# AdaLN transformer block: the fourth mask block sum moved directly behind the third row set, orders around it changed, and three transposes one product further down

### Which function is being tuned?

```python
x = L0_attn_data                       # 2 x 512 x 512, float32
mod = (_silu(L0_c) @ L0_wmod).reshape(L0_c.shape[0], 6, 1, -1)
sa, ca, ga, sb, cb, gb = (mod[:, 0], mod[:, 1], mod[:, 2], mod[:, 3], mod[:, 4], mod[:, 5])
ga = (2 * (ga >= 0) - 1) * jnp.maximum(jnp.abs(ga), 0.25)
gb = (2 * (gb >= 0) - 1) * jnp.maximum(jnp.abs(gb), 0.25)
h = _layernorm(x, axis=-1) * (1 + ca) + sa
x = x + ga * _L0_attn_ref(h, L0_attn_weight, L0_attn_mask)
h = _layernorm(x, axis=-1) * (1 + cb) + sb
x = x + gb * _L0_ffn_ref(h, L0_ffn_Wg, L0_ffn_Wu, L0_ffn_Wd, L0_ffn_ag, L0_ffn_au, L0_ffn_ad)
# attn: 512x512 weight, 32x32 blocks whose mask sums to 0 are dropped, out = h @ w_masked.T
# ffn:  (silu(h @ Wg.T * ag) * (h @ Wu.T * au)) @ Wd.T * ad, 1376 inner features
```

### What was edited?

The fourth `mask_blocks` now stands directly behind `rows_third` in TensorE's order, into bank 7 instead of 6 and without its wait for the third copy of rows; `columns(2)`, which writes the same bank, now waits for all four `keep_blocks`. VectorE does `sum_mask(3)` and `keep_blocks(3)` ahead of `mod_columns(2)`, and the last `keep_in_place` behind the gate's sums. ScalarE copies the third rows before two block moves and not one, modulates tile 5 before it issues three small loads, and one weight check moves from before the feed-forward loop into its first step. VectorE's first transposes are interleaved with `gate_linear` differently. In batch 1's linear layer transposes 8, 9 and 10 stand one product later.

```diff
-BLK_BANK = [7, 6, 7, 6]
+BLK_BANK = [7, 6, 7, 7]
-CHECKS_AT = {0: 1, 1: 1, 2: 1, 3: 1, 4: 1, 5: 1}
+CHECKS_AT = {0: 2, 1: 1, 2: 1, 3: 1, 4: 1, 5: 1}
...
             move_first(act, BY_SYNC + 2)
+            copy_rows(2)
             move_first(act, BY_SYNC + 3)
-            copy_rows(2)
             move_first(act, BY_SYNC + 4)
             modulate(3)
             copy_gate(0, bank[6])
             modulate(4)
             store_first_gate(act)
+            modulate(5)
             act.dma_start(scal[:, 0:C - 1, :], scales).then_inc(d_small, 16)
             act.dma_start(adc[:, :], down_scale).then_inc(d_small, 16)
             act.dma_start(scal[0:FT, C - 1, :], scales_tail).then_inc(d_small, 16)
-            modulate(5)
...
             round_gu(0)
-            check_chunk(next(check_at))
             check_chunk(next(check_at))
...
             normalise(1)
-            for j in range(GRP):
-                keep_in_place(j)
+            keep_in_place(0)
+            keep_in_place(1)
+            keep_in_place(2)
             sum_mask(3)
+            keep_blocks(3)
             mod_columns(2)
-            keep_blocks(3)
             gate_sums()
             guard_first_gate()
+            keep_in_place(3)
             transpose_first(0)
-            for t in range(TT):
-                gate_linear(0, t)
+            gate_linear(0, 0)
+            gate_linear(0, 1)
             transpose_first(1)
+            gate_linear(0, 2)
+            gate_linear(0, 3)
             transpose_first(2)
             transpose_first(3)
...
-                    pe.wait_ge(keep_ok, [1, 1, 3][n])
+                    pe.wait_ge(keep_ok, [1, 1, KT][n])
...
-                if k % 2:
-                    pe.wait_ge(rows_copied, 2 if k == 1 else 3)
+                if k == 1:
+                    pe.wait_ge(rows_copied, 2)
...
-                (2, 1): [rows_third],
-                (2, 2): [lambda: columns(2), lambda: mask_blocks(3)],
+                (2, 1): [rows_third, lambda: mask_blocks(3)],
+                (2, 2): [lambda: columns(2)],
...
-                    if (k, t) == (1, 3):
+                    if (k, t) == (2, 0):
                         transposes(8)
                         transposes(9)
-                    if (k, t) == (2, 0):
+                    if (k, t) == (2, 1):
                         transposes(10)
```

### What did one profiled run look like?

How to read it: one execution, slowest core, us unless ns; L and a number is a source line. 1 busy time by engine, 2 the same in 40 slices (tenths; PEclk the granted TensorE clock), 3 DMA queues, 4 the chain that set the end, 5 groups by cost and what they waited for, 6 DMA issues and landing times.

```text
span 172.0 us, 2493 instructions
## 1 busy us (share of the span) xinstructions
PE 166.2 (97%) x856; PEld 127.6 (74%) x856; DVE 111.6 (65%) x229; ACT 80.9 (47%) x113; POOL 30.1 (17%) x38
## 2 busy tenths in 40 slices
PE   6999998999999999999999999999999999999992
PEld 6955554456478878888888888888888888888881
DVE  6968966995646999878685594457444412443584
ACT  3034024558799965785446634355233543252200
POOL 1324402940177410001000000009300000000000
PEclk9999999999999999999999999999999999999999
DMA  5999987999999402430000003002300000000015
GB/s 169 378 405 399 406 227 205 394 354 404 408 412 389 124 4 59 97 92 0 6 0 4 0 4 110 13 4 107 143 0 4 0 4 4 2 0 4 0 67 183
DMA packets 12774, 24.00 MB, mean 140 GB/s; under 512 B 3056, under 2 KB 5360, under 8 KB 12368
## 3 DMA queue, kind: packets, MB, share of 16 engines
q1 hardware_dynamic: 11040, 22.03, 35.6%
q10 hardware_dynamic: 1712, 1.66, 3.1%
HBM read 19.74 MB, written 2.11 MB: 127 GB/s over the span
## 4 chain that ended last, share of the span: by engine, by line
PE 90%; DMA 4%; SPq 2%; DVE 2%; POOL 1%; issue 0%; POOLq 0%
PE bank L995 47%; PE bank L1065 20%; PE bank L978 16%; DMA modw<-in_mod_ln 4%; PE bank L886 3%; PE bank L1051 2%; PE bank L957 2%; SPq L286 1%; POOL awork L375 1%; SPq L292 1%; DVE xt L876 0%; DVE xn L793 0%; DVE xt L867 0%; DVE xn L873 0%; PE bank L1127 0%
## 5 line engine op out<-in xcount | busy, mean ns | idle before, releaser
L995 PE MATMUL bank<-ht,whi_gu 128*128 128x512 f32 x352 | 83.6, 391 | 0.0
L995 PEld LDWEIGHTS bank<-ht,whi_gu 128*128 128x128 f32 x352 | 65.6, 188 | 13.9 <-issue 0.7
L774 DVE SCALAR_TENSOR_TENSOR awork<-bank,scal,awork 128x512 f32<-128x512 f32 x22 | 16.5, 750 | 44.0 <-PE bank L995 40.4
L1065 PE MATMUL bank<-whi_dn,in_split 128*128 128x512 f32 x148 | 37.0, 389 | 0.0
L538 ACT ACTIVATE awork<-bank,scal 128x512 f32<-128x512 f32 x22 | 15.2, 689 | 44.9 <-PE bank L995 44.9
L1065 PEld LDWEIGHTS bank<-whi_dn,in_split 128*128 128x128 f32 x148 | 27.8, 188 | 5.8
L978 PE MATMUL bank<-awork,wffn 128*128 128x512 f32 x64 | 30.4, 603 | 0.8 <-POOL awork L375 0.6
L480 ACT ACTIVATE whi_gu<-wffn 128x1024 fp32r<-128x1024 f32 x22 | 23.3, 1059 | 6.6 <-PE bank L995 6.6
L978 PEld LDWEIGHTS bank<-awork,wffn 128*128 128x128 f32 x64 | 11.0, 190 | 11.3 <-issue 9.5
L473 ACT ACTIVATE junk<-wffn 128x1536 uint8<-128x1536 uint16 x11 | 16.2, 1477 | 1.3 <-DMA wffn<-in_w_down 1.2
L783 DVE TENSOR_TENSOR in_split<-awork,in_split 128x512 fp32r<-128x512 f32 x21 | 15.5, 739 | 0.7
(11 more groups left out here) (80 smaller groups left out, 117.7 us busy)
## 6 DMA issues: line engine op xcount, KB each, us to landing
wffn<-in_w_gu SPq DMA_DIRECT2D x10, 512.0 KB, 9.1
modw<-in_mod_ln SPq DMA_DIRECT2D x6, 512.0 KB, 6.5
wffn<-in_w_down SPq DMA_DIRECT2D x10, 256.0 KB, 10.5
xt<-in_x SPq DMA_DIRECT2D x8, 256.0 KB, 5.6
modw<-in_mod_gate SPq DMA_DIRECT2D x2, 1024.0 KB, 13.1
maskt<-in_att_mask SPq DMA_DIRECT2D x4, 256.0 KB, 7.7
awork<-in_att_w SPq DMA_DIRECT2D x4, 256.0 KB, 7.7
modw<-in_mod_ln SPq DMA_DIRECT2D x1, 1024.0 KB, 6.8
```

The lines of the kernel that those rows point to most:

```text
L774: dve.scalar_tensor_tensor(inner[:, s % 2, :], bank[gu_bank(s, 1)][:, :], scal[:, c, 1:2], silu_g[:, s % 2, :], ALU.mult, ALU.mult).then_i ...
L995: return pe.matmul(bank[gu_bank(s, u)][:, :], w, h, start=(k == 0 and part == 0), stop=(k == KT - 1 and part == 1))
L1065: last = pe.matmul(bank[4 + t][:, :], h, w, start=(c == 0 and part == 0), stop=(c == C - 1 and part == 1))
```

### What were the times without the change?

| | before |
|---|---|
| time, median of 3 runs | 174.51 us (174.18 to 174.6) |
| the profiled execution's time | 173.73 us |
| its span | 172.0 us |
| TensorE busy (PE) | 166.2 us, 97% |
| VectorE busy (DVE) | 111.6 us, 65% |
| ScalarE busy (ACT) | 80.9 us, 47% |
| GpSimd busy (POOL) | 30.1 us, 17% |
| TensorE on the chain that ended last | 90% |

### What happened to the run time?

The edit hardly moved the run time (-0.42%).

The changed kernel takes 173.79 us (median of 8 runs, 173.49 to 174.27) beside 174.47 us for the kernel before in the same comparison (8 runs, 174.18 to 175.12). The ratio is 0.9958, with a 95% interval of 0.9941 to 0.9975: faster by 0.42%, some 0.7 us, and clear of noise.

The account below looks back on a forecast made before the run. TensorE was taken to set the time: 0.61 us of closed wait less up to 0.1 gives 0.5 to 0.6 us off 174.51, so 173.95 us, range 173.5 to 174.6; faster by over 0.3% got 0.54.

Parts of the forecast that it names:

- Main cause: Ahead of the fourth weight tile's first product: TensorE's 0.61 us wait for GpSimd's masking goes, with half a microsecond of room.
- One term: ScalarE's modulation of the fourth weight tile, now also hanging on the comparison, could replace the closed wait: up to 0.1 us.
- The step that failed: Batch 1's linear layer: transposes 8 wait for VectorE's rows, costing most of the 0.6 us lead unless put one product later.
- The other side: Later block moves and gate copy delay batch 1's tiles or feed-forward input; TensorE waits 1 us more, 175.0 us; slower: 0.06.

### Why the time came out as predicted, and which step did not hold

**Main cause, as forecast.** TensorE was the bottleneck and stood idle for 0.61 us ahead of the fourth weight tile's first product, waiting for GpSimd's masking, because the block sum that the masking hangs on stood behind one product and the turning of the rows. Directly behind the row set it lets the masking start 0.68 us after that set ends and not 1.65 us after. The stretch from the third row set to the first feed-forward product went from 26.10 to 25.47 us, and the kernel from 174.47 to 173.79 us. With only the sum moved the stretch is 25.60 us and the kernel takes 173.86 us, beside 174.31 for the kernel before in the same comparison; with only the sum put back it is 26.10 us and 174.41 us. That isolates it.

**The sizes.** 0.5 to 0.6 us was forecast and the traces give 0.63, the medians 0.68; 173.95 us was forecast and 173.79 measured, well inside the range. One term was too small: up to 0.1 us was allowed for ScalarE's modulation of the same tile taking over as the last wait, and it took 0.22 us (the four matmuls of two products took 1.94 us in the chain, where four of 0.43 us need 1.72). The block sum in front of the turned rows pushes that chain back: the modulation began 1.47 us after the end of the row set before and with the sum put back (25.21 - 23.74, 25.43 - 23.96), and begins 1.69 us after with the change (26.44 - 24.75). From the kernel before:

```profile
25.21 0.46 ACT L458 ACTIVATE wffn<-bank,modc 128x128 f32<-128x128 f32 x1 [1.02 <-DVE modc L648]
```

That the size came out so near is in part luck, because a term on the other side was left out: the wait had also cost a restart. The product behind it took 1.10 us for two matmuls, where a pair in an unbroken stream takes 0.86, and that 0.24 us went with the wait. So 0.61 + 0.24 - 0.22 = 0.63 us. The two products and the small work ahead of the fourth tile take 2.25 us in both orders (23.74 to 25.99 before; after, 24.75 to 27.00, which is 26.14 and one pair of 0.86).

**The step that failed.** The prediction held that the second layer's first transposes come "just in time", and that the gain would mostly be lost there unless they were moved one product down. With the three transposes put back, nothing waits: the stretch is 25.48 us against 25.47, and the time 173.86 us. Two readings were wrong. From the timeline and the chain of the kernel before, and from the timeline of the kernel after:

```profile
36.85 2.08 DVE L609 TENSOR_SCALAR xn<-xt,mv,rstd 128x512 f32<-128x512 f32 x4
...
38.91 0.86 PE bank L978 x2
39.77 0.87 PE bank L957 x8
```

```profile
40.42 0.14 PEld L960 LDWEIGHTS bank<-ident,xn 128*128 128x128 f32 x1 [0.24 <-issue]
```

First, the transposes' weight load at 39.18 us, with 0.24 us of idle "released" by VectorE, was taken for a late load. But 0.24 us is the ordinary distance between weight loads in this stretch: the same load shows it after the change too, where the rows had been ready for over a microsecond. And the load ran ahead of its matmul: the rows were ready at 38.93 (36.85 + 2.08) and the matmuls before the transposes ran until 39.77, so there were 0.84 us of slack, less the 0.14 us of the load itself. With the sum alone moved, the rows came 0.37 us ahead of the transposes' matmuls (38.59 and 38.96), and still these had no gap. How much less would do no trace shows. The Trainium skill, in "TensorE: Matmul & The Clock Gate", section "Step-by-step: what each phase is for", says that weight loads are pulled ahead of matmuls in flight; the trace agrees, with that load 0.59 us before the matmul stream reached it.

Second, the transposes' input was treated as fixed in time while TensorE moved. It hangs in part on the gate, which TensorE turns right behind the masked product: before, VectorE's first step with the gate waited for ScalarE's copy of it (0.22 us), with the change it did not. The normalised rows ended 16.64 us after the start of the third row set before and 15.96 us after it with the change, 0.68 us sooner. The first reading is enough for the miss, though: with the sum alone moved the rows came hardly sooner (16.61 us), and nothing waited.

**What the rest of the change does.** With everything but the moved sum the normalised rows come after 16.58 us, with the sum alone after 16.61 us, with both after 15.96. In the trace with the sum alone VectorE's first turn of batch 1 waited until 28.02 us for the block moves. Whether its old order causes that is not shown: in that trace SyncE's moves took 3.7 us from issue to landing (median of seven), against 3.4 before and 2.1 with the change, and there is one trace of each. All this went into slack that TensorE doesn't use. What shows in the stretch is one block copy less ahead of the mask's column sums: 0.10 of the 0.13 us between 25.60 and 25.47.

**The other side.** The forecast way to a slower kernel, the later block moves holding back batch 1's tiles, did not come up: the 18 matmuls behind the gate's four take 7.73 us before and after, and from their end to the first feed-forward product it is 12.53 us in both.

### What carries over to other kernels?

A chain over three engines (column sums and comparison on VectorE, the block sum on TensorE, the masking on GpSimd) starts as early as its one step on the bottleneck engine; if that step is tiny, put it at the first place where its input is ready, and look at which chain then ends last, since whatever it is put in front of is pushed back. Before guarding a gain with a second move, check the slack where the matmul stands, not where its weight load stands, and check whether the producer hangs on the same wait that is being removed. For changes below half a per cent, compare the traces from the last point that both orders share: the medians of 12 runs left the kernel with the sum alone moved unclear, while the stretch was 26.10 us in both kernels that have the wait, 25.60 with the sum alone, 25.47 after the whole change and 25.48 with the transposes put back. Each is from one trace.

### What did the runs show of the hardware that was not expected?

**A tiny VectorE operation that waits for GpSimd.** The gate's second small step, with two inputs in SBUF, took 0.89 us in the kernel before. From its timeline:

```profile
25.38 0.17 DVE L679 TENSOR_SCALAR gscr<-colv 128x8 f32<-128x8 f32 x1
25.39 1.07 POOL L375 TENSOR_TENSOR awork<-awork,keep 128x512 f32<-128x512 f32 x1 [5.45 <-DVE keep L641]
...
25.58 0.89 DVE L681 SCALAR_TENSOR_TENSOR gcol<-gscr,colv 128x8 f32<-128x8 f32 x1
```

It ends at 26.47, with GpSimd's masking (26.46), while the step before it, with one input, took 0.17 us beside the same masking. In the kernel after the masking is over at 26.48, and the same step takes 0.17 us:

```profile
26.68 0.17 DVE L680 SCALAR_TENSOR_TENSOR gcol<-gscr,colv 128x8 f32<-128x8 f32 x1
```

With the sum put back it took 0.89 us again (25.80 to 26.69, the masking until 26.67), with the sum alone moved 0.17. The Trainium skill, in "SBUF — State Buffer", section "Who interferes with whom", says that a VectorE instruction with two SBUF inputs contends with a GpSimd instruction that reads SBUF; all five traces agree: 0.89 us in the two where the step meets the masking, 0.17 us in the three where it comes later. That TensorE waited for the gate because of it no trace shows.

**A start that varies by over a microsecond.** TensorE's order up to the third row set is the same in all five kernels (before, after, the sum alone moved, the sum put back, the transposes put back), yet it began at 22.29, 23.30, 21.98, 22.51 and 22.77 us in their profiled executions. In the one where it began last VectorE waited for a tile of the input (timeline of the kernel after):

```profile
7.44 0.69 DVE L574 BATCH_NORM_STATS2 bns<-xt 128x6 f32<-128x512 f32 x1 [1.04 <-DMA xt<-in_x]
```

In the kernel before the same step began at 6.14 with no wait. The start of the row set 1.01 us later is more than the change's gain, and is why the spans, 172.0 and 172.4 us, stand in the wrong order. Why that load landed late the traces don't show. Behind the start of the feed-forward part the five traces also differ by up to 0.34 us (123.55 to 123.89). The largest piece stands at 82 to 83 us: 16 matmuls that take 3.63 us in the chain of the kernel before take 3.91 us with the sum alone moved, and 3.96 us behind 0.09 us of idle with the sum put back. The profile names nothing that they waited for.
